# A mixture-of-experts kernel: each expert's weights fetched as three 512 KB transfers, one behind the other, in place of two at once

### Which function is being tuned?

```
x   = x + layernorm(attention(layernorm(x)))          # 4 x 1024 tokens of 512
x   = x + layernorm(ffn(layernorm(x)))
ffn:  h       = rmsnorm(x) * norm_w
      scores  = softmax(h @ router_w.T)                # 32 experts, the best 4 of each token
      routed  = sum over the 4 experts e of  gate * (silu(h @ w1[e][:, :256]) * (h @ w1[e][:, 256:])) @ w2[e]
      shared  = (silu(h @ sg) * (h @ su)) @ sd
      out     = x + routed + shared
```

### What does the change do?

SP fetches expert e + 2 in three transfers of 512 KB, each the source of one third, and waits for each to land before it starts the next; the tile of `x2` is started when the third has landed. ACT waits before each copy for that third alone, and in the branch behind the loop too. The counts per expert go from 32 to 48.

```
@@ -1628,14 +1628,23 @@
         @block.sync
         def _(sp):
+            def load_third(e, r):
+
+                s, n = e % 2, (e + 2) % E
+                src = w2[n] if r == 2 else w1[n, r * 2 * P:(r + 1) * 2 * P]
+                sp.dma_start(raww[:, s, r * QC:(r + 1) * QC].rearrange("p (c f) -> p c f", c=2), src.rearrange("(c p) f -> p c f", p=P)).then_inc(raw_in[s], 16)
+                return 48 * (e // 2 + 1) + 16 * (r + 1)
+
             for e in range(E - 1):
                 sp.wait_ge(wl_ready, e * 3 + 3)
-                load_expert(sp, raww, e % 2, w1[(e + 2) % E], w2[(e + 2) % E], raw_in[e % 2])
+                for r in range(3):
+                    landed = load_third(e, r)
+                    sp.wait_ge(raw_in[e % 2], landed)
                 if e < X2N:
                     sp.dma_start(x2[:, e], x2_t[e]).then_inc(x2_in, 16)
             for i in range(HS):
                 sp.dma_start(hs[:, i], h_t[NS + i, :, 0:M]).then_inc(hs_in, 16)
-            sp.wait_ge(raw_in[0], 32 * (E // 2 + 1))
+            sp.wait_ge(raw_in[0], 48 * (E // 2 + 1))
@@ -1702,7 +1711,7 @@
             for s in range(2):
-                act.sem_inc(raw_in[s], 32)
+                act.sem_inc(raw_in[s], 48)
@@ -1717,7 +1726,7 @@
                         with act.If(r < 3):
-                            wait_apart(act, raw_in[1 - s], j * 32 + 32 * (s + 1))
+                            wait_apart(act, raw_in[1 - s], j * 48 + r * 16 + (48 * s + 16))
                             nc.scalar.copy(wh[:, 1 - s, third(r)], raww[:, 1 - s, third(r)]).then_inc(wh_ready, 1)
@@ -1726,6 +1735,7 @@
                         with act.If(n < m + 1):
                             wait_apart(act, dn_done, t0 + 1)
+                            wait_apart(act, raw_in[1 - s], j * 48 + (48 * s + 16 * m + 16))
                             nc.scalar.copy(wh[:, 1 - s, m * QC:(m + 1) * QC], raww[:, 1 - s, m * QC:(m + 1) * QC]).then_inc(wh_ready, 1)
```

### What does the profiler show before the change?

How to read it: one execution, slowest core, us unless ns; L and a number is a source line. 1 busy time by engine, 2 the same in 40 slices (tenths; PEclk the granted TensorE clock), 3 DMA queues, 4 the chain that set the end, 5 groups by cost and what they waited for, 6 DMA issues and landing times. The chain is left out here.

```text
span 3833.9 us, 73808 instructions
## 1 busy us (share of the span) xinstructions
PE 3427.0 (89%) x20373; PEld 2903.6 (76%) x20375; DVE 2253.4 (59%) x4900; ACT 1603.6 (42%) x3576; POOL 1635.9 (43%) x2112
## 2 busy tenths in 40 slices
PE   6999999999999999999899998985898999999987
PEld 5788777887878878778777787874686777777766
DVE  6665665656556565565665656655664454444448
ACT  2543534435344353443534435443123454444443
POOL 3433334333343333433334333345422555555548
PEclk9999999999999999999999999996899999999989
DMA  2111112111021210111121101126333777767767
GB/s 82 59 31 40 40 34 100 62 35 48 26 62 34 101 51 25 60 34 35 51 97 55 39 29 51 35 69 229 96 108 102 172 181 159 192 156 180 170 140 277
DMA packets 231764, 339.78 MB, mean 89 GB/s; under 512 B 20304, under 2 KB 105552, under 8 KB 230640
## 3 DMA queue, kind: packets, MB, share of 16 engines
q1 hardware_dynamic: 198128, 244.43, 19.7%
q0 software_dynamic: 33280, 91.02, 11.3%
HBM read 225.00 MB, written 110.38 MB: 87 GB/s over the span
## 5 line engine op out<-in xcount | busy, mean ns | idle before, releaser
L571 DVE TENSOR_TENSOR ptl<-TP,pth 128x512 fp32r<-128x512 f32 (+1 forms) x640 | 406.4, 635 | 231.3 <-ACT pth L742 223.7
L820 PE MATMUL O<-pth,vh 128*128 128x256 f32 (+1 forms) x1280 | 401.1, 313 | 55.9 <-DVE ptl L571 55.9
L742 ACT CAST pth<-TP 128x512 fp32r<-128x512 f32 (+1 forms) x640 | 344.5, 547 | 217.6 <-PE TP L908 216.4
L559 DVE TENSOR_REDUCE negmax<-S 128x1 f32<-128x384 f32 (+7 forms) x512 | 379.4, 748 | 27.2 <-PE S L893 25.3
L820 PE MATMUL S<-kTh,qTh 128*128 128x512 f32 (+3 forms) x768 | 302.5, 394 | 87.2 <-ACT work L734 40.1
L822 PE MATMUL O<-pth,vl 128*128 128x256 f32 (+1 forms) x1280 | 359.3, 281 | 0.0
L821 PE MATMUL O<-ptl,vh 128*128 128x256 f32 (+1 forms) x1280 | 358.6, 280 | 0.0
L820 PE MATMUL S<-wph,xTh 128*128 128x512 f32 (+1 forms) x1024 | 354.2, 346 | 3.5 <-issue 1.7
L402 POOL TENSOR_TENSOR work<-work,cst 128x320 f32<-128x320 f32 x128 | 132.3, 1034 | 504.8 <-ACT work L726 504.8
L821 PE MATMUL S<-wpl,xTh 128*128 128x512 f32 (+1 forms) x1024 | 346.6, 338 | 0.0
L822 PE MATMUL S<-wph,xTl 128*128 128x512 f32 (+1 forms) x1024 | 345.3, 337 | 0.0
(11 more groups left out here) (319 smaller groups left out, 9341.8 us busy)
## 6 DMA issues: line engine op xcount, KB each, us to landing
raww<-in_L_ffn_w_dram SPq DMA_DIRECT2D x33, 1024.0 KB, 7.8
stage<-in_L_attn_w_aq_dram SPq DMA_DIRECT2D x68, 256.0 KB, 2.9
raww<-in_L_ffn_w_dram SPq DMA_DIRECT2D x33, 512.0 KB, 11.2
stage<-in_L_attn_w_ao_dram SPq DMA_DIRECT2D x64, 256.0 KB, 2.6
work<-in_L_attn_x_dram SPq DMA_DIRECT2D x64, 256.0 KB, 2.8
xt_d<-work SPq DMA_DIRECT2D x64, 256.0 KB, 3.0
a<-acc_d SPq DMA_DIRECT2D x64, 256.0 KB, 3.9
h_d<-work SPq DMA_DIRECT2D x40, 256.0 KB, 3.0
```

Of the source, the lines that this page charges most:

```text
L559: nc.vector.tensor_reduce(negmax[:, n % 4:n % 4 + 1], S[:, a, 0:(IB * ib + a + 1) * P], AX_X, ALU.max, negate=True).then_inc(max_ready, 1)
L571: nc.vector.tensor_tensor(ptl[:, n % 2, 0:w], TP[:, n % 2, 0:w], pth[:, n % 2, 0:w].bitcast(F32), ALU.subtract).then_inc(tp_lo, 1)
L742: nc.scalar.copy(pth[:, n % 2, 0:w], TP[:, n % 2, 0:w]).then_inc(tp_hi, 1)
L820: mm(out, ah, bh, start=first, stop=False)
```

### How fast was the old version?

| what | value |
|---|---|
| median of 3 runs | 3832.74 us (3829.89 to 3833.71) |
| the profiled execution's own time | 3835.85 us |
| its span | 3833.9 us |
| granted clock of TensorE, mean over the span | 0.976 |
| busy: PE, DVE, ACT, POOL | 89%, 59%, 42%, 43% of the span |
| weight transfers of w1, median time from issue to landing | 7.8 us, 1024 KB each, 33 of them |
| weight transfers of w2, the same | 11.2 us, 512 KB each, 33 of them |
| tiles of x2, the same | 11.3 us, 256 KB each, 27 of them |

### What was predicted before the run?

PE was taken as the bound of the experts stage (busy 723.05 of 780 us). Gather waits of 36.7 us less 11 us for later thirds gave 26 us, so a median of 3807 us, range 3793 to 3834.

### Did it help?

The kernel now needs 0.78% less time.

The changed kernel takes 3801.89 us in the median of 4 runs (3797.99 to 3805.47), the one before 3831.49 us on the same footing: a ratio of 0.9922, 95% interval 0.9905 to 0.9939, or 30 us less. 26 us were forecast. The profiled execution took 3805.47 us with a span of 3803.7 us, against 3835.85 and 3833.9.

The account below looks back on a forecast made before the run.

Parts of the forecast that it names:

- The mechanism: DMA queues: POOL's transfers stand behind SP's 1.75 MB burst; with a paced third the gather lands after 6.15 us, not 7.4.
- the 36.7 us: Experts stage: PE's 34 waits for gathered rows that have not landed, taken as the prize of the change.
- The fair share: Rival: engines take turns between the two queues, so queue depth doesn't matter and waits stay at 36.7 us; 3833 us, chance 0.16.
- the slack: POOL's gathers: one may be late by 2.2 us (6.2 less 4.0) before PE notices.
- The term of the later thirds: New meetings of paced thirds and x2 tile with gathers and scatters: 0.35 us per expert, 11 us in all.
- the lower end: Lower bound on the cost of thirds meeting gathers and scatters: nothing, against 1.2 us for each third from above.
- the 18.1 us: Experts stage: PE's waits for the split of the activation, which no transfer feeds directly; not counted in the sum.
- the low end: Bottom of the forecast range: all 36.7 us of gather waits gone and some of the 18.1 behind them, 3793 us.
- The costs set to nothing: SP's waits and extra issue, delayed x2 and hs, ACT's waits by thirds and register steps (13 us, hidden): no cost.
- Half of it: Rival: the first third keeps half of each first wait; 18 us stay, gain 13 us, 3820 us, chance 0.22.
- three waits for one: Slower rival: each third stops PE about 0.7 us, 65 us of waits for 36.7; 3861 us, chance 0.12.
- Late weights: Rival: thirds of one expert, over 27 us, run into the next's and PE waits on weights; almost no chance, within 0.12.

Follow-up runs that it names:

- e1: Changed kernel with the three thirds issued without waiting for landings and ACT waiting for all three; ratio 0.9967 to the kernel before.
- e2: Kernel before with its transfers paced: w1 of 1024 KB, then w2 of 512 KB, then the x2 tile, each after the last landed; ratio 0.9989.
- e10: Kernel before with only the x2 tile held back until w1 and w2 have landed; ratio 0.9995.
- e8: Changed kernel with ACT and DVE reading the next expert's entry inside the tile loop, and one branch for two; 3783.1 us, ratio 0.9861 to the kernel before.
- e11: Kernel before, burst kept, with the next expert's entry read inside the tile loop and one branch for two; ratio 0.9976.
- e4: Changed kernel with ACT waiting for the whole expert again instead of by thirds, SP's pacing kept; ratio 0.9916 to the kernel before.
- e3: Changed kernel with the 256 KB x2 tile issued beside the first third, not behind the last; ratio 0.9915 to the kernel before.
- e12: Changed kernel with six paced 256 KB transfers, the next entry read inside the tile loop and one branch for two; ratio 0.9915 to the kernel before.

### Why was the prediction right, and where not?

- **The mechanism** held. The late gather is the one begun just ahead of the burst, for 31.8 of the 36.7 us; with a third in place of the burst it lands within the 6.2 us that it has (5.5 in the row above, 6.15 forecast), and the stretch that was 97.5% SP's is now 91.4% POOL's. Pacing and cutting are both needed: e1 has the cut without the pacing, e2 the pacing without the cut, and they win 0.33% and 0.11% of the 0.78%, the latter hardly clear of nothing (0.0 to 0.22%).
- **Its wording was too wide.** The prediction blamed all of the 1.75 MB. Only the first 860 KB count for that gather (e2, e10); what stands behind them costs a later one 4.9 us. The fair share, which it set against its own view, is borne out so far: depth stops mattering beyond some 430 packets. It still isn't the rival's result, because a third ends before the gather needs it to. And the gather that it took as one outside the burst, issued at 3131.05, still met the tile of `x2` (issued at 3121.5, landed 11.5 us later). Its 4.0 us are near the low end of all gathers (3.4 to 9.0, median 4.5); with the median the slack is 1.7 us and not 2.2, which is hardly more than the 1.6 of a third.
- **The term of the later thirds was mis-sized.** 0.35 us per expert, 11 us, were put down for three new meetings; 1.5 us in 3 waits were measured, though gathers took 5.3 us to land in the median where they took 4.5. A third alone is less than the slack of a gather, and that argument, 1.6 us against 2.2, would have carried the lower end, nothing.
- **Two terms were missing**, and one nearly cancels with the mis-sized one: 36.7 - 1.5 is 35.2 us won, the wait for the split of the activation gives 10.0 back, and with 0.1 of other waits PE's idle time falls by 25.3 us. That this is so near the 26 of the sum is luck. The step that failed is leaving the 18.1 us where they were; the low end even hoped for some of them to go. They grew to 28.1, because part of ACT's step between experts had been hidden under late gathers (e8, e11). The second is PE's busy time, 10.1 us less. "DVE and the clock stay as they are" was said: DVE did, and the clock didn't, with 15 us less at its lower level.
- **The costs set to nothing were nothing that shows**: SP's waits, the delayed `x2` (e10), ACT's register work and its waits by thirds (e4). For the delayed `hs` there is no run of its own; `finish` took 102.2 us, and 99 to 102 in the experiments. A third lands in 5.1 us in the median, 4.0 to 6.4, where 5.5 was taken.
- **The rivals.** Half of it didn't come, nor three waits for one; e3 shows how near the latter's edge lies, at 768 KB in flight. Late weights did not come with thirds and did with sixths and shorter experts (e12).

What stays open: why 1024 KB in one transfer costs some 10 us more than in two or four, with the same bytes in flight, and some 6 us of the fall in busy time.

### What carries over to other kernels?

Where a bulk load shares the DMA engines with a small transfer that an engine waits for, compare the slack of the small one with the time of the bulk that can be in flight beside it; here 2.2 us against 0.33 MB per us, some 0.73 MB. Waits were 1.5 us with 512 KB in flight, 4.8 with 768 KB and 22.7 or more with 1024 KB. Below the edge, finer pacing wins nothing and takes the time out of the queue that issues it. When a wait is taken away, look for the one that it covered: here it was register work between two loops, worth another 0.6%.

### What was unexpected of the hardware?

- Beyond a point more queued bulk doesn't mean more delay: a gather beside 512, 768 or 896 packets of weights ended 5.9 to 6.3 us behind the issue, and beside 256 or 384 after 4.6 and 4.9.
- A wait of PE can cost more than its length: waits for rows of 2.31, 2.43 and 2.49 us each brought 3.4 us at a granted clock of 0.50 (1.2 GHz), though one of 2.13 did not. In such a stretch the first product took 668 ns a matmul, where it takes 416 at 1.00.
- ACT takes 1.08 us from one loop over tiles to the next with no wait in it, and moving a load out of that step and putting its two branches under one, on ACT and DVE, won 0.61% where the pacing had won 0.78%.
